# A gated cross-attention and expert layer: a new order up to the first scores, retimed steps, and slot reads ahead of weight reads

## The chip, the cores and the metric

The kernel runs on one core of a Trainium2 chip. The metric is the device time of one execution in microseconds. The core's engines are TensorE (PE in the profile, with its weight loads as PEld), VectorE (DVE), ScalarE (ACT), GpSimd (POOL) and SyncE (SP, which mostly issues DMAs). Each has a queue of its own and works it off in order; they wait for one another by semaphores.

## The reference

Four sequences of 512 tokens with 256 features go through cross-attention with 16 heads of 16 features, and then through a feed-forward layer of 8 experts, of which each token uses one. Cut to what matters:

```python
xn = layernorm(x)
q, k, v = heads(xn @ Wq.T + bq), heads(ctx @ Wk.T + bk), heads(ctx @ Wv.T + bv)
scores = q @ k.T / sqrt(16) + adj
weights = softmax(where(mask == 0, -inf, scores))
x = x + tanh(g_xattn) * ((weights @ v) @ Wo.T + bo)
xn = layernorm(x)
probs = softmax(xn @ gate_w.T); e = argmax(probs)
x = x + tanh(g_ffn) * probs[e] * (relu(xn @ w1[e] + b1[e]) @ w2[e] + b2[e])
```

## The kernel before, in words

The work of a sequence (a "batch" `b` in the code) is 64 tiles: 16 heads by 4 blocks of 128 queries. For a tile TensorE computes the scores (line 911, a bf16 matmul of 512 columns; q and k are split into three bf16 parts each, stacked in `stack`, so that one matmul has the precision of f32). VectorE adds the masked adjacency `adjm` and takes the row's extreme in one instruction (1509). The shift by it is done by POOL (661), and in two of eight tiles, those with `n % 8` 3 and 6, by ScalarE (1204). TensorE transposes the result (921), ScalarE takes the exponential out of PSUM (1179), and TensorE weighs the values with it, a group of eight tiles at a time (933).

These works are a software pipeline written out by hand. Each engine has a function `step(b, n)` for tile `n`, and calls it for `n` from 0 to `LAG` (10) and then, for each sequence, from 10 to 74; steps 64 to 73 of a sequence are the first ten tiles of the next. All other work is hung into steps by tables: `USES` and `LAST_USES` (for the last sequence) say at which step TensorE does a smaller matmul job in one of two PSUM banks: values, the next sequence's transposes and projections, and the tail of the rows (heads, turn, out, normed, gate, rank), the latter for rows of this or the sequence before. Other tables place VectorE's, ScalarE's and POOL's parts: `STATS_STEPS`, `RSTD_STEP` and `NORM_STEPS` the layernorm of x two sequences ahead, `MASK_STEPS` POOL's subtraction of the penalty (590), `ABS_STEPS` and `SHUT_STEPS` ScalarE's making of the penalty from the mask, `SLOT_STEPS` the scatters of routing entries.

Ahead of the first tile each engine has a setup of its own order. SP loads x, Wq, ctx, Wk, the mask, adj, Wv, Wo and small things. TensorE turns Wq and Wk (791), x and ctx (808), projects q and k (814), turns Wv, Wo and the gate's weights (978) and then starts with scores. ScalarE evacuates in the same order, issues five of the DMAs that stack the parts (340; SP issues the others), makes the penalties of all four blocks of rows (1164, 1168) and evacuates Wv, Wo and the gate. VectorE normalizes the x of sequence 0, splits q and k into parts, then takes statistics and the norm (1304) of the x of sequence 1, and starts with tiles. POOL does four masks and the reciprocal root of that norm (542).

Routing: the rank of a token among those of its expert gives it a place, and POOL scatters an entry of 8 bytes per token (token number, weight) into `slot_d` in DRAM (624), 128 tokens per DMA. After three of the four sequences the number of full tiles of 128 tokens per expert is partly known: five "early" expert tiles are computed between the last rows of attention, the other 18, the "late" tiles, in a loop at the end. For an expert tile SP reads its slots (480 early, 500 late) and the expert's `w1`, a megabyte (468 early, 508 late); POOL gathers the tokens' rows by the slots' numbers (640, 720), TensorE transposes them (989, 1065) and does the hidden layer (1001, 1076) and the output layer (1014, 1086); VectorE adds up, POOL scatters the rows to the output (653, 736).

SP's queue at the end of attention holds: wait for the table of experts (`e_eid`), read two `w1`, wait for 7/8 of the scores, read two `w2`, wait for the scatters (`r_scat`), read five slots. At the hand-over: wait for `r_eid`, read two `w1`, wait for `r_scat`, read two slots.

Of the kernel before, what the change touches and what calls it, by code (L numbers as in the profile page):

```python
# [25 lines left out]
def build(nc, x, ctx_in, mask, g_xattn, g_ffn, adj, Wq, bq, Wk, bk, Wv, bv, Wo, bo,  # L26
# [40 lines left out]
    FIRST_ACT = 5  # L67
# [9 lines left out]
    def before(n, bufs):  # L77
# [5 lines left out]
        if n < TILES:  # L83
# [67 lines left out]
    with ExitStack() as st:  # L151
# [14 lines left out]
        wraw = pt_flat[:, 0:4 * EC * E].rearrange("p (w m e) -> p w m e", w=4, m=EC)  # L166
# [22 lines left out]
        zrow = early[0:1, 0:E]  # L189
        gate_r = early[0:X, 2 * E:3 * E]  # L190
# [18 lines left out]

        b2b = maski[:].rearrange("p t s -> p (t s)").bitcast(F32).rearrange("p (x e) -> p x e", x=X)  # L210
# [144 lines left out]
        def _(sp):  # L355
# [27 lines left out]
            for m in range(EC):  # L383
                for g in range(NQ):
                    for t in range(2):
                        sp.wait_ge(s_parts, 2 * m + t + 1)
                        first = m == g == 0 and t == 1
                        stack_in(sp, ds(0, 1), t, g, m, m + 1, range(FIRST_ACT if first else 0, PAIRS),
                                 s_first[m * NQ + g])
# [81 lines left out]
            sp.wait_ge(e_eid, 1)  # L471
            for s in range(2):
# [4 lines left out]
            sp.wait_ge(r_scat, B * (16 * QT))  # L477
            for s in range(EARLY):
                at = sp.value_load(base_i[0:1, s:s + 1], min_val=0, max_val=X * TOK)
                sp.dma_start(slots[:, s], slot_d[ds(at, P), :]).then_inc(e_slots, 16)  # L480
# [47 lines left out]
        def _(po):  # L528
# [75 lines left out]
            for qt in range(QT):  # L604
# [1117 lines left out]
```

## Time and profile before

| | us |
|---|---|
| median of 3 runs | 594.37 (593.92 to 595.9) |
| the profiled execution | 596.28 |
| its span | 594.5 |
| TensorE busy | 522.1 (88%) |
| VectorE, ScalarE, POOL busy | 300.4, 304.8, 303.8 (51% each) |
| idle of TensorE ahead of the late tiles' matmuls (1076, 1086), in total | 0.7 |

The profile shows one execution. A line of the timeline gives the start of an instruction (or of a merged run of them, with their number behind x), its duration, the engine, the line of the kernel, the operation with what it writes and reads, and in brackets how long the engine had been idle and whose event ended that. The chain of waits follows the last instruction back to what released it. TensorE's busy time has modelled ends, so a stretch shown as busy can still hold slack.

### The profile page before, as it was taken

Reading aid. Unit: us, or ns where it says so; the run is one execution under the profiler, and the core shown is the slowest. Engines: PE = TensorE matmul, PEld = TensorE weight load, DVE = VectorE, ACT = ScalarE, POOL = GpSimd, SP = SyncE. Lnnn points to the kernel's source line nnn. Section 1 sums busy time; section 2 is a strip of 40 time slices with the busy share of each in tenths; the row PEclk is TensorE's granted clock in tenths of the full one; section 3 lists DMA queues with packets and bytes.
Section 4 is the critical chain, followed back from the end, with each engine's and each line's share of the span. In section 5 each row is a group of like instructions: output and inputs, shape, how many; then the busy total and the mean of one; then the engine's idle time right before and its main releaser. Section 6 shows DMA issues by size and latency. Waiting matters only on the chain.

```text
span 594.5 us, 13298 instructions
## 1 busy us (share of the span) xinstructions
PE 522.1 (88%) x3962; PEld 398.2 (67%) x4010; DVE 300.4 (51%) x908; ACT 304.8 (51%) x675; POOL 303.8 (51%) x461
## 2 busy tenths in 40 slices
PE   4659998889999799999889998869978999999992
PEld 3247566557566556666657665648867999999991
DVE  2655577876577867667855878804500111111110
ACT  4456677555677555668555666534222333333330
POOL 6163466673466655367465446542424444444440
PEclk9969999999999989999989999989989999999997
DMA  9532514503113742003550074987083655555630
GB/s 296 164 105 96 168 37 158 176 24 107 36 37 131 158 69 72 2 12 113 166 103 2 18 252 139 235 260 287 27 186 103 201 194 194 186 194 193 194 98 0
DMA packets 51390, 77.20 MB, mean 130 GB/s; under 512 B 9944, under 2 KB 34600, under 8 KB 51208
## 3 DMA queue, kind: packets, MB, share of 16 engines
q1 hardware_dynamic: 46840, 67.92, 37.8%
q0 software_dynamic: 4096, 8.29, 4.5%
q8 instruction: 28, 0.46, 0.4%
q14 instruction: 26, 0.21, 0.2%
q10 hardware_dynamic: 400, 0.33, 0.2%
HBM read 52.76 MB, written 7.89 MB: 102 GB/s over the span
## 4 chain that ended last, share of the span: by engine, by line
PE 24%; DMA 16%; issue 8%; DVE 6%; POOL 3%; SPq 2%; ACT 1%; POOLq 1%; another core or an unknown queue 0%; DVEq 0%; ACTq 0%
DMA out_y<-cT,sidx 11%; PE bank L921 6%; PE bank L933 4%; DVE prob L1509 3%; PE bank L1086 2%; PE bank L911 2%; PE bank L1001 2%; PE bank L1076 2%; DMA slots<-slot_d 2%; DMA slot_d<-pair,posi 2%; POOL rows L727 1%; PE bank L814 1%; DMA rows<-xn_d,gidx 1%; PE bank L895 1%; PE bank L1014 1%
## 5 line engine op out<-in xcount | busy, mean ns | idle before, releaser
L1509 DVE CUSTOM_DVE_ANT_0 prob<-bank,adjm 128x512 f32<-128x512 f32 x256 | 172.9, 688 | 87.7 <-issue 51.9
L661 POOL TENSOR_SCALAR prob<-prob,negmax 128x512 f32<-128x512 f32 x192 | 133.7, 701 | 141.9 <-DVE negmax L1509 136.7
L1179 ACT ACTIVATE pt<-bank 128x512 f32<-128x512 f32 x256 | 150.6, 594 | 95.5 <-PE bank L921 88.3
L921 PE MATMUL bank<-ident,prob 128*128 128x128 f32 x1024 | 156.8, 276 | 12.4 <-ACT pt L1179 4.0
L921 PEld LDWEIGHTS bank<-ident,prob 128*128 128x128 f32 x1024 | 126.2, 142 | 47.4 <-issue 16.5
L1236 ACT ACTIVATE adjm<-bank,colsm 128x128 f32<-128x128 f32 x184 | 52.3, 368 | 109.3 <-PE bank L1076 83.5
L911 PE MATMUL bank<-w2s 128*128 128x512 bf16 x209 | 81.3, 390 | 5.3 <-DVE negmax L1509 4.5
L933 PE MATMUL bank<-pt,vals 128*32 128x256 f32 x1024 | 71.5, 400 | 0.7 <-DVE vals L1323 0.5
L1076 PEld LDWEIGHTS bank<-xT,pt 128*128 128x128 f32 x576 | 67.1, 192 | 1.8 <-ACT xT L1230 1.0
L1076 PE MATMUL bank<-xT,pt 128*128 128x128 f32 x576 | 67.3, 275 | 0.7 <-ACT xT L1230 0.7
L1086 PE MATMUL bank<-w2s,adjm 128*128 x288 | 65.2, 379 | 0.0
L1684 DVE TENSOR_TENSOR cT<-bank,maski 128x256 f32<-128x256 f32 x18 | 7.6, 425 | 113.6 <-PE bank L1086 113.6
L1204 ACT ACTIVATE prob<-prob,negmax 128x512 f32<-128x512 f32 x64 | 45.9, 716 | 34.9 <-DVE negmax L1509 34.6
L1086 PEld LDWEIGHTS bank<-w2s,adjm 128*128 128x128 f32 x288 | 53.3, 190 | 6.5
L911 PEld LDWEIGHTS bank<-w2s 128*128 128x128 bf16 x256 | 26.0, 102 | 29.9 <-DVE negmax L1509 14.8
L933 PEld LDWEIGHTS bank<-pt,vals 128*32 128x32 f32 x1024 | 27.6, 112 | 24.5 <-issue 12.4
L624 POOL DMA_INDIRECT slot_d<-pair,posi x20 | 20.8, 1041 | 13.6 <-DVE posi L1432 6.5
L590 POOL TENSOR_TENSOR adjm<-adjr,maski 128x512 f32<-128x512 f32 x16 | 20.4, 1277 | 12.2 <-issue 12.2
L736 POOL DMA_INDIRECT out_y<-cT,sidx x18 | 18.0, 1002 | 15.1 <-DVE cT L1689 10.2
L720 POOL DMA_INDIRECT rows<-xn_d,gidx x18 | 18.0, 1000 | 14.3 <-POOL gidx L718 14.3
L727 POOL DMA_INDIRECT rows<-x_d,xidx x18 | 17.4, 968 | 14.2 <-POOL xidx L725 13.4
L1014 PE MATMUL bank<-w2s,adjm 128*128 x80 | 20.2, 408 | 4.7 <-ACT adjm L1236 4.2
(190 smaller groups left out, 583.8 us busy)
## 6 DMA issues: line engine op xcount, KB each, us to landing
pt<-in_L_ffn_w SPq DMA_DIRECT2D x20, 1024.0 KB, 6.9
w2s<-parts SPq DMA_DIRECT2D x96, 128.0 KB
w2s<-in_L_ffn_w SPq DMA_DIRECT2D x8, 1024.0 KB
maski<-in_mask_Bx1xSxS_ik SPq DMA_DIRECT2D x4, 1024.0 KB, 5.3
w2s<-parts SPq DMA_DIRECT2D x59, 64.0 KB, 2.1
xres<-in_x SPq DMA_DIRECT2D x18, 128.0 KB, 2.2
x_d<-rows SPq DMA_DIRECT2D x18, 128.0 KB
xn_d<-rows SPq DMA_DIRECT2D x18, 128.0 KB
```

The lines of the kernel that those rows point to most:

```text
L661: po.tensor_scalar(prob[:, m], prob[:, m], -1.0, negmax[:, m:m + 1], ALU.mult, ALU.add).then_inc(s_shpool, 1)
L727: po.indirect_dma_start(rows[:, v, 0:E], None, x1_d, bass.IndirectOffsetOnAxis(ap=xidx[:, v:v + 1], axis=0)).then_inc(f_x1[v], 16)
L911: pe.matmul(sc_bank[m][:], q, k, start=True, stop=True).then_inc(s_score, 1)
L921: mm = pe.transpose(tr_bank[n % NTB][:, c * P:(c + 1) * P], prob[:, n % TILES % NB, c * P:(c + 1) * P], ident[:])
L933: mm = pe.matmul(pv_bank[32 * j:32 * j + 32, (g % 2) * HALF:(g % 2 + 1) * HALF], vals[:, c, hg * HG + j, :], pt[:, g % 2, c, j, :], start= ...
L1014: mm = pe.matmul(early_y_bank(s), hT[:, u, c], w, start=c == 0, stop=c == FC - 1)
L1076: mm = pe.matmul(h_bank(u, c), w1s[:, v, k, c * P:(c + 1) * P], xgT[:, u, k], start=k == 0, stop=k == EC - 1)
L1086: mm = pe.matmul(y_bank(u), hT[:, u, c], w2s[:, ds(e, 1), c, :].rearrange("p x e -> p (x e)"), start=c == 0, stop=c == FC - 1)
L1179: act.activation(pt[:, g % 2, :, j, q2 * P:(q2 + 1) * P], tr_bank[c % NTB][:].rearrange("p (c q) -> p c q", c=QT), ACT.Exp).then_inc(s_cac ...
L1204: act.activation(prob[:, m], prob[:, m], ACT.Identity, scale=-1.0, bias=negmax[:, m:m + 1]).then_inc(s_shact, 1)
L1236: act.activation(hT[:, u, c], h_bank(u, c), ACT.Relu, bias=b1c[:, ds(e * FC + c, 1)]).then_inc(f_hT, 1)
L1509: ve.tensor_tensor_reduce(out=prob[:, m % NB], in0=sc_bank[m % NS][:], in1=adjm[:, qt], scale=-1.0, scalar=BIG, op0=ALU.add, op1=ALU.min, ...
```

## The change

Up to the first scores: TensorE gets filler matmuls at four places; ScalarE makes the first two penalties between its evacuations and the other two behind 8 more DMA issues that it takes over from SP; Wv, Wo and the gate are turned and evacuated in steps 2, 4 and 6 of the first tiles; VectorE does x's norm of sequence 1 in steps 2 to 5 instead of ahead of step 0; POOL does two masks instead of four there. The raw weights lie in the other half of `pt`, and two small buffers move out of `prob`.

```diff
+            def keep_busy(n):
+                for _ in range(n):
+                    pe.matmul(bank[0][:, 0:2 * P], ones[:], ident[:].bitcast(BF16), start=True, stop=True)
+            keep_busy(15)
             turn_w(0, setup_at("Wq"))
+            keep_busy(16)
             turn_w(1, setup_at("Wk"))
...
+            keep_busy(8)
             for j, (n, what, k) in enumerate(NEXT_USES):
...
-            turn_w(2, setup_at("Wv"))
-            turn_w(3, setup_at("Wo"))
...
+            pe.wait_ge(s_parts, 2)
+            keep_busy(46)
             for n in range(LAG):
                 step(0, n, USES)
+                if n == WV_STEP:
+                    turn_w(2, setup_at("Wv"))
+                if n == WO_STEP:
+                    turn_w(3, setup_at("Wo"))
...
```

```diff
-    FIRST_ACT = 5
+    FIRST_ACT = (5, PAIRS, 0, 0)
...
             for j, (n, what, k) in enumerate(NEXT_USES):
                 next_use(0, first_next(j), what, k, 0)
-            act.wait_ge(s_parts, 2)
-            stack_in(act, ds(0, 1), 1, 0, 0, 1, range(FIRST_ACT), s_first[0])
-            for qt in range(QT):
+                if (what, k) == ("next ctx", 1):
+                    take_abs(0, 0)
+                    shut_out(0, 0)
+                if (what, k) == ("next k", 0):
+                    take_abs(0, 1)
+                    shut_out(0, 1)
+                if (what, k) == ("next q", 1):
+                    act.wait_ge(s_parts, 2)
+                    stack_in(act, ds(0, 1), 1, 0, 0, 1, range(FIRST_ACT[0]), s_first[0])
+            stack_in(act, ds(0, 1), 1, 1, 0, 1, range(FIRST_ACT[1]), s_first[1])
+            for qt in range(QT // 2, QT):
                 take_abs(0, qt)
                 shut_out(0, qt)
...
-            for t in range(QT):
-                norm(1, t)
+            for n in range(LAG):
+                step(0, n, USES)
+                if n in FIRST_NORM_STEPS:
+                    norm(1, FIRST_NORM_STEPS.index(n))
```

In the steps: the lower two masks of a sequence are done by POOL in its own steps 13 and 15 instead of steps 67 and 69 of the sequence before; other tables are shifted by a step or two.

```diff
-                  + [(45, "heads", 2), (46, "heads", 3), (49, "turn", 2), (52, "turn", 3), (53, "out", 2),
-                     (56, "out", 3), (60, "normed", 2), (62, "gate", (2,)), (63, "normed", 3),
-                     (65, "gate", (3,))], key=lambda use: use[0])
+                  + [(45, "heads", 2), (46, "heads", 3), (50, "turn", 2), (52, "turn", 3), (53, "out", 2),
+                     (56, "out", 3), (61, "normed", 2), (63, "gate", (2,)), (64, "normed", 3),
+                     (66, "gate", (3,))], key=lambda use: use[0])
-    ROW_STEPS = ({36: 0, 39: 1, 59: 2, 62: 3}, {25: 0, 27: 1, 57: 2, 59: 3})
-    SHIFT_STEP, EXP_STEP, PICK_STEPS = (45, 33), (47, 34), ((48, 49, 50), (35, 36, 37))
-    STATS_STEPS, RSTD_STEP, NORM_STEPS = (60, 61, 64, 65), 66, (68, 69, 70, 71)
+    ROW_STEPS = ({36: 0, 39: 1, 59: 2, 63: 3}, {25: 0, 27: 1, 57: 2, 59: 3})
+    SHIFT_STEP, EXP_STEP, PICK_STEPS = (45, 33), (46, 34), ((47, 48, 49), (35, 36, 37))
+    STATS_STEPS, RSTD_STEP, NORM_STEPS = (61, 62, 64, 65), 66, (67, 69, 71, 73)
-    SLOT_STEPS, SCATTERED_STEP = ((53, 54, 55, 57), (41, 43, 45, 47)), (72, 60)
-    TABLE_STEPS = tuple(range(41, 53))
+    SLOT_STEPS, SCATTERED_STEP = ((53, 55, 57, 59), (41, 43, 45, 47)), (72, 60)
+    TABLE_STEPS = (41, 42, 43, 44, 45, 48, 49, 50, 51, 52, 57, 58)
+    INDEX_STEP = TILES - 2
-    MASK_STEPS = {42: 0, 44: 1, 67: 2, 69: 3}
+    MASK_STEPS, LATE_MASK_STEPS = {42: 0, 44: 1}, {13: 2, 15: 3}
```

At the end of attention and at the hand-over: slots are read ahead of weights, POOL takes the slot numbers at step 62, the last weighing stands ahead of the first expert tile, and the fourth early scatter behind the first late gathers.

```diff
             sp.wait_ge(e_eid, 1)
+            sp.wait_ge(r_scat, B * (16 * QT))
+            for s in range(EARLY):
+                at = sp.value_load(base_i[0:1, s:s + 1], min_val=0, max_val=X * TOK)
+                sp.dma_start(slots[:, s], slot_d[ds(at, P), :]).then_inc(e_slots, 16)
             for s in range(2):
                 early_w1(s)
...
             sp.wait_ge(r_eid, 1)
-            for v in range(2):
-                load_w1(v, v)
             sp.wait_ge(r_scat, (B + 1) * (16 * QT))
             for v in range(2):
                 load_slots(v, v)
+            for v in range(2):
+                load_w1(v, v)
...
+            for c in range(QT):
+                weigh(B - 1, GROUPS - 1, c)
             pe.wait_ge(s_masked, B * TILES)
             pe.wait_ge(e_eid, 1)
             early_turn(0)
-            for c in range(QT):
-                weigh(B - 1, GROUPS - 1, c)
...
             early_scatter(2)
-            early_scatter(3)
...
             for v in range(2):
                 gather_x(v, 0, v)
+            early_scatter(3)
             early_scatter(4)
```

## Rows read from the trace of the kernel before

**Rows 1.** Timeline of the start: start, duration in us, engine, line, operation, [idle before <-releaser].

```profile
10.74 1.94 PE L808 MATMUL bank<-ident,xin 128*128 128x128 f32 x8 [0.77 <-ACT wT L1112]
...
14.63 3.10 PE L814 MATMUL bank<-xT,wT 128*128 128x512 f32 x4
...
17.57 1.88 PE L814 MATMUL bank<-cT,wT 128*128 128x512 f32 x4
...
20.55 19.83 SPq L340 DMA_DIRECT2D w2s<-parts  x31
...
23.45 3.24 ACTq L340 DMA_DIRECT2D w2s<-parts  x5
...
32.63 0.35 PE L978 MATMUL bank<-ident,prob 8*128 8x8 f32 x2 [6.40 <-ACT wT L1106]
...
33.31 1.06 PE L911 MATMUL bank<-w2s 128*128 128x512 bf16 x2 [0.33 <-issue]
...
34.82 1.38 DVE L1304 TENSOR_SCALAR xin<-xin,mv,rstd 128x256 f32<-128x256 f32 x4 [5.59 <-POOL rstd L542]
...
36.12 0.68 DVE L1509 CUSTOM_DVE_ANT_0 prob<-bank,adjm 128x512 f32<-128x512 f32 x1
...
38.68 0.72 ACT L1204 ACTIVATE prob<-prob,negmax 128x512 f32<-128x512 f32 x1 [5.39 <-DVE negmax L1509]
```

**Rows 2.** Timeline, a score matmul and the transposes behind it.

```profile
41.08 0.38 PE L911 MATMUL bank<-w2s 128*128 128x512 bf16 x1
...
41.30 0.60 PE L921 MATMUL bank<-ident,prob 128*128 128x128 f32 x4
```

**Rows 3.** Busy us by stretch: length, PE, PEld, DVE, ACT, POOL, clock, DMA, GB/s.

```profile
123.40:134.50 11.10, 9.41 (x81) 6.11 (x81) 9.58 (x26) 7.04 (x14) 7.31 (x10) 1.00 0.00 1
...
307.90:316.00 8.10, 7.63 (x75) 5.21 (x75) 5.38 (x18) 6.22 (x12) 6.26 (x8) 1.00 0.03 7
```

**Rows 4.** Timeline, VectorE's norm of x at a seam.

```profile
129.36 1.36 DVE L1304 TENSOR_SCALAR xin<-xin,mv,rstd 128x256 f32<-128x256 f32 x1 [1.10 <-POOL rstd L542]
```

**Rows 5.** Waits of TensorE, 36 to 391 us: us in total, times, longest.

```profile
PE bank L900 <- DVE rows L1375: 4.4, 5, 1.3
...
PE bank L861 <- DVE onehot L1414: 3.7, 3, 1.2
```

**Rows 6.** Timeline of the end of attention.

```profile
368.90 1.01 POOL L624 DMA_INDIRECT slot_d<-pair,posi  x1 [0.16 <-issue]
...
380.66 7.31 SPq L480 DMA_DIRECT2D slots<-slot_d  x5
...
390.54 1.25 ACT L1179 ACTIVATE pt<-bank 128x512 f32<-128x512 f32 x2
```

**Rows 7.** Chain of waits, 355 to 470 us: start, us, what held the chain.

```profile
387.62 3.44 DMA slots<-slot_d
...
392.28 3.10 DMA parts<-xn_d,eidx
...
395.92 3.51 PE bank L933 x32
...
428.26 10.62 DMA slot_d<-pair,posi
...
439.62 7.25 DMA slots<-slot_d
...
452.19 3.83 PE bank L1076 x32
```

**Rows 8.** Timeline of the hand-over to the late tiles.

```profile
436.00 2.17 ACT L1236 ACTIVATE adjm<-bank,colsm 128x128 f32<-128x128 f32 x8 [11.20 <-remote]
...
445.42 3.62 PE L1014 MATMUL bank<-w2s,adjm 128*128 x16
```

**Rows 9.** DMA issues on the page: count, KB each, median us to landing.

```profile
pt<-in_L_ffn_w SPq DMA_DIRECT2D x20, 1024.0 KB, 6.9
...
w2s<-parts SPq DMA_DIRECT2D x59, 64.0 KB, 2.1
```

More of the change, by code:

```diff
@@ L386, in _ @@
                         sp.wait_ge(s_parts, 2 * m + t + 1)
-                        first = m == g == 0 and t == 1
-                        stack_in(sp, ds(0, 1), t, g, m, m + 1, range(FIRST_ACT if first else 0, PAIRS),
+                        stack_in(sp, ds(0, 1), t, g, m, m + 1, range(FIRST_ACT[m * NQ + g] if t == 1 else 0, PAIRS),
                                  s_first[m * NQ + g])
@@ L476, in _ @@
                 load_w2(e)
[L477 to L480, printed above, removed]
             tail_pair(last, last * QT, 2, last * QT + 2)
@@ L603, in _ @@
             po.wait_ge(s_adj, 16)
-            for qt in range(QT):
+            for qt in range(QT // 2):
                 mask(0, qt)
@@ L670, in step @@
                     slots_written(b)
+                if n in LATE_MASK_STEPS:
+                    if b > 0 and LATE_MASK_STEPS[n] == QT // 2:
+                        wait_apart(po, s_masked, b * TILES)
+                    mask(b, LATE_MASK_STEPS[n])
                 if last:
+                    if n == INDEX_STEP:
+                        early_index()
                     return
@@ L972, in _ @@
                 next_rest(0, first_next(j), what, k)
-            turn_w(2, setup_at("Wv"))
-            turn_w(3, setup_at("Wo"))
-            pe.wait_ge(s_gatew, 16)
-            o = bank_free(0, setup_at("gate"))
-            for k in range(EC):
-                mm = pe.transpose(o[:, k * X:(k + 1) * X], gate_r[:, k * P:(k + 1) * P], ident[0:X, 0:X])
-            mm.then_inc(s_m, 1)
+            pe.wait_ge(s_parts, 2)
+            keep_busy(46)
             pe.wait_ge(t_ones, 2)
@@ L982, in _ @@
                 step(0, n, USES)
+                if n == WV_STEP:
+                    turn_w(2, setup_at("Wv"))
+                if n == WO_STEP:
+                    turn_w(3, setup_at("Wo"))
+                if n == GATE_STEP:
+                    pe.wait_ge(s_gatew, 16)
+                    o = bank_free(0, setup_at("gate"))
+                    for k in range(EC):
+                        mm = pe.transpose(o[:, k * X:(k + 1) * X], gate_r[:, k * P:(k + 1) * P], ident[0:X, 0:X])
+                    mm.then_inc(s_m, 1)
             for b in range(B - 1):
@@ L1205, in step @@
                                    bias=negmax[:, m:m + 1]).then_inc(s_shact, 1)
+            act.wait_ge(s_half, 2)
             for j, (n, what, k) in enumerate(NEXT_USES):
                 next_use(0, first_next(j), what, k, 0)
[L1209 to L1212 removed]
+                if (what, k) == ("next ctx", 1):
[9 more added lines that the diff above has]
+            for qt in range(QT // 2, QT):
                 take_abs(0, qt)
                 shut_out(0, qt)
[L1215 to L1222 removed]
             for n in range(LAG):
                 step(0, n, USES)
+                if n == WV_STEP:
+                    turned_w(2, setup_at("Wv"))
+                if n == WO_STEP:
+                    turned_w(3, setup_at("Wo"))
+                if n == GATE_STEP:
+                    gate = setup_at("gate")
+                    act.wait_ge(s_m, ready(0, gate))
+                    act.activation(gateT[:].rearrange("p k x -> p (k x)"), sp_bank[gate % 2][:, 0:EC * X],
+                                   ACT.Copy).then_inc(s_md[gate % 2], 1)
+                    act.wait_ge(s_bcast, 64)
+                    act.activation(tg[:], gr[:], ACT.Tanh).then_inc(s_tg, 1)
             for b in range(B - 1):
@@ L1592, in _ @@
             ve.sem_inc(s_osb, 2)
-            for n in range(LAG):
-                step(0, n, USES)
             for b in range(B - 1):
```

27 lines of the change are left out of this document (8 added, 19 removed).

## The prediction, made before the change was run

> **What bounds the kernel now.** TensorE works through most of the span and the other engines about half of it, so what counts is where TensorE doesn't work, or works slowly. I read the timeline of the start, then the busy time of single stretches, then what TensorE waited for, then the chain of waits that ended last. They show four places.
>
> The start. TensorE transposes x from 10.74 us at 1.94 us per eight transposes and projects q in 3.10 us; the k projection right behind takes 1.88 [rows 1], and later four transposes take 0.60 [rows 2]. So it works at the 1.2 GHz level up to about 17.5, whatever the clock row of the page reads there, and at 2.4 GHz after it had worked from 10.74 on without a gap of a microsecond. Then it stands 6.40 us ahead of the gate's transposes, because ScalarE evacuates Wv and Wo behind four masks; VectorE stands 5.59 us for the second sequence's norm of x, which it does ahead of its first tile. The first masked tile is at 36.12, and the two scores ahead of it ran at the half clock again [rows 1].
>
> The seams between sequences. Eight tiles take 11.10 us where the second sequence begins and 8.10 where the last does [rows 3]. The first has the norm of x in it, with VectorE waiting 1.10 us for the reciprocal root [rows 4]; the other has not. TensorE also waits for rank's one-hot (3.7 us in 3 times) and for normed rows (4.4 us in 5) [rows 5].
>
> The end of attention. The last exponentials end at 391.79, but the slot numbers of the first expert tiles are read only from 380.66 to 387.97 [rows 6] and landed 3.44 us after the last issue; the gather behind them takes 3.10; and TensorE, which has that tile's transposes ahead of the last weighing, starts the weighing at 395.92 [rows 7].
>
> The hand-over to the late expert tiles. The last slot scatter is seen landed 10.62 us after its issue, the slot reads take 7.25 us behind two megabytes of weights issued before them, and the late loop starts at 452.19 [rows 7]. ScalarE stood 11.20 us up to 436.00 in that stretch, for something that the trace can't name [rows 8]. From 452.19 on TensorE has its next matmul ready each time, so a microsecond won before that point is won at the end.
>
> **The change part by part.** *Fillers.* 85 matmuls of 256 bf16 columns are added (15, 16, 8, 46). The trace of before has none. A score matmul of 512 such columns lets the next instruction start 0.22 us later at the full clock (41.08 to 41.30 [rows 2]); two of them took 1.06 us at the half clock [rows 1]. So a filler costs between 0.11 and 0.27 us. Covers: TensorE has nothing to do for some 3.5 us until Wq, 2 until Wk, under 1 until x is normed, 6.5 from the last projection to the first scores, 13 in all, against 9.4 us at 0.11 and 23 at 0.27. I take 0.27 for the first 15 (under their cover) and 0.11 behind them: nothing lost. What they buy: q at 1.88 instead of 3.10 and, twice, eight transposes at 1.20 instead of 1.94, 2.7 us together; ScalarE's evacuations take part of it back: 2 us (bounds 0 and 2.7).
>
> *Order up to the first scores.* SP's stack issues begin 2 us earlier, at 18.5 instead of 20.55. Eleven stand ahead of the first scores, 0.65 us each by ScalarE's five in 3.24 [rows 1], and 2.1 to land [rows 9]: 27.8. ScalarE's five no longer stand behind its second evacuation of k (0.7): 20.7 to 23.9, with a new wait for VectorE's parts at their head; behind them stand that evacuation (24.6), and behind it VectorE's last split, three instructions of 0.7 by its tile's 0.68 (26.7). Then ScalarE issues eight more (5.2, to 29.8), does masks 2 and 3, four activations at the 0.72 of its shift (32.7), evacuates Wv (0.7), and reaches its first shift at 33.4 instead of 38.68 [rows 1]. VectorE needs the statistics of x, at about twice the norm's 1.38, and no longer the norm: tile 0 at 29.4 instead of 36.12, with the norm between tiles 2 and 5. So -6.7 on VectorE and -5.3 on ScalarE, which then also evacuates Wo and the gate among its first exponentials. With the clock up from the first score on I take -6, bounds -3 (no clock won) and -7.
>
> *Retimed steps.* The masks of the lower half leave the seam (steps 67, 69) for steps 13 and 15, where TensorE computes values and POOL has room; the slot scatters spread to 53, 55, 57, 59; rank's inputs come a step earlier, normed rows a step later, x's norm goes to 67, 69, 71, 73. If that took TensorE's waits in three seams (3 x 2.1) and all of the 3.0 us by which a seam with x's norm is longer (twice), it would win 12.3. But the norm stays, and at step 67 VectorE asks for the root a tile earlier, so its wait of 1.10 can grow by one tile's 0.7. I take a third, -4, bounds +1.5 and -9. SP's next mask load moves ten steps back with the masks; nothing needs it for ten steps more. In the last sequence six steps of the expert table come later: the same work on VectorE, at 0; its result is some 1.5 us later, for which only SP waits.
>
> *Slot reads ahead of weights, end of attention.* SP now waits for the last slot scatter (issued at 368.90 [rows 6]), reads five slots, then loads weights. At the 10.62 us of the other scatter the reads run from 379.5 to 386.8 and land at 390 at the latest. POOL takes the numbers at step 62; behind that wait stands its shift of the last tile, for which TensorE waits: 0 to 1 us late. The gather lands at about 393; the weighing, now ahead of that tile's transposes, starts with the end of the exponentials: 391.9 instead of 395.92, -4 (bounds -2.5 and -5). Late next are the weights: issued at 387, 6.9 us to land [rows 9], 394 for a first use near 395.
>
> *The same at the hand-over.* All of it arrives 4 us earlier. With a landing of 10.62 us the scatter is done at 434.9 and the reads at 439, at the 3.44 us of the other reads; the old distance from there to the loop, 5.3 us (446.87 to 452.19), gives 444.2. Weights issued at 437 land at 443.9. TensorE ends the early tiles at 449.04 - 4 = 445.0 [rows 8] if ScalarE's stall stays, and 1.5 us later the loop starts: 446.5, 1.7 us beyond the inherited 4. Without the stall it is 444.2, that is 4; and if the scatter lands in 4 us where no weights run beside it, 440.7, that is 7.5. I take 4, as the stall lies in the stretch that the weight loads filled (bounds 1.5 and 7.5). The fourth early scatter, moved behind the gathers, lands in time in which POOL waits.
>
> The Trainium skill (DMA: Bandwidth & Descriptors, Specifications) says that writes below 512 bytes become read-modify-writes; a slot entry has 8 bytes. By that rule the 10.62 us are the scatter's own, whatever stands beside it: the sum would be 2.5 us less, and that is the second rival.
>
> Sum: -6 - 4 - 4 - 4 = -18. The profiled execution took 596.28 us (span 594.5), so 578.3; the median of the runs lies 1.9 below it: 576.4, say 576.
>
> **The rivals.** *More* (25%): the scatter lands in 4 us, and the seams give 7: -6 - 7 - 4 - 7.5 = -24.5, about 570. For it: the 10.62 us, the 7.25 us and the stall coincide with the weight loads. Against: no row names the cause.
>
> *The scatter is slow by itself* (20%): reads wait for it as before, and ScalarE's stall stays: the hand-over gives 1.5, and the sum is -15.5, about 579. For it: the last megabytes were issued 3 us after it, and yet it took 7 more.
>
> *Half clock* (11%): fillers at 0.27 cost 10 us more than their cover in a start that wins 6 otherwise, or TensorE drops between them: the start gives 0, the rest as forecast less a little, -10, about 584. Against: TensorE rose to the full clock in the old start too.
>
> *The order does nothing* (5%): transfers and ScalarE's thirteen issues set the first scores, weights instead of slots the first expert tile: -2 at each end, about 592.
>
> *Slower* (4%): fillers stand in TensorE's queue ahead of real work. If one costs what a score does at the half clock, 0.53, 85 cost 45 us against 13 of cover: 32 lost against 18 won, about 608. It decides from (13 + 18)/85 = 0.36 us a filler; against it stand the 0.22 us of 512 columns.
>
> **How the numbers follow.** Forecast 35%, rivals 25, 20, 11, 5 and 4. The likeliest is 576. The range goes from 566 (the first rival with the seams at their bound) to 587 (beyond the half clock). What differs by under 0.3% (1.8 us) can't be told from no change: faster 0.93, same 0.03 (the far side of the fourth rival), slower 0.04.
>
> **What would show it.** Right: q's projection at 1.9 us, the first masked tile at 29 to 30, ScalarE's first shift near 33; under 10 us per eight tiles in seams with x's norm; no gap of TensorE between the last exponentials and the weighing; the loop's first tile 16 to 20 us before 452.19. Wrong: scores that wait for fillers, a longer wait for the root at step 67, TensorE waiting for weights at the first early tile, a slot scatter that takes 10 us with nothing beside it.

## The result, and the profile after

| | before | changed |
|---|---|---|
| median of the runs, us | 594.88 (593.92 to 595.9, 4 runs) | 587.48 (586.97 to 589.63, 4 runs) |
| profiled execution / its span, us | 596.28 / 594.5 | 587.11 / 585.3 |

The change makes the kernel faster by 1.1%: the ratio is 0.9892, with a 95% interval from 0.9854 to 0.993. Timed again beside other kernels (e14 below) it was 0.9818 (0.9774 to 0.9861), at 583.01 us. I had forecast 576 and 566 to 587; 587.48 lies just outside, on the slow side, and 583.01 inside. About half of the 18 us came: 9.2 between the two profiled spans.

Where they came, by the two profiled executions (lead of the changed kernel over the one before; forecast and measured are both sums up to that point):

| point | before, us | changed, us | lead forecast | lead measured |
|---|---|---|---|---|
| first masked tile | 36.12 | 31.51 | 6.7 | 4.6 |
| first masked tile of sequence 2 | 123.47 | 119.47 | 7.3 (a third of the seams' 4 in it) | 4.0 |
| first masked tile of sequence 4 | 307.94 | 296.74 | 10 | 11.2 |
| last masked tile | 387.06 | 377.01 | 10 | 10.05 |
| second early tile's hidden block | 405.87 | 397.35 | 14 | 8.5 |
| first late tile | 452.19 | 441.17 | 18 | 11.0 |
| end of the span | 594.5 | 585.3 | 18 | 9.2 |

Up to the last masked tile the sum holds to 0.1 us, but by luck: its two terms miss by 3.4 us each, in opposite directions. Then the lead shrinks where it should have grown by 4.

The timeline of the changed kernel's start (columns as in [rows 1], to whose lines these answer):

```profile
10.27 1.06 PE L819 MATMUL bank<-ident,xin 128*128 128x128 f32 x8
...
13.27 1.96 PE L825 MATMUL bank<-xT,wT 128*128 128x512 f32 x4 [0.17 <-ACTq L1152]
...
18.35 21.62 SPq L342 DMA_DIRECT2D w2s<-parts  x32
...
21.42 4.77 ACTq L342 DMA_DIRECT2D w2s<-parts  x5
...
26.23 0.69 ACT L1160 ACTIVATE parts<-bank,colsm 128x512 bf16<-128x512 f32 x1 [6.65 <-issue]
...
31.51 0.69 DVE L1537 CUSTOM_DVE_ANT_0 prob<-bank,adjm 128x512 f32<-128x512 f32 x1
...
34.63 0.72 ACT L1221 ACTIVATE prob<-prob,negmax 128x512 f32<-128x512 f32 x1
```

TensorE is as fast as forecast (1.06 and 1.96 instead of 1.94 and 3.10), and SP's issues begin at 18.35. But ScalarE's five issues take 4.77 us, 0.95 each, where [rows 1] had five in 3.24. The second evacuation of k, behind them, starts at 26.23; VectorE's last split waits for it, and x's statistics for that.

The end of attention, from three timelines of the changed kernel (GpSimd's last gather, TensorE, ScalarE); it answers to [rows 6] and to the weighing in [rows 7]:

```profile
385.20 0.95 POOL L647 DMA_INDIRECT xT<-x_d,eidx  x1 [0.30 <-issue]
```

```profile
381.79 1.93 PE L944 MATMUL bank<-pt,vals 128*32 128x256 f32 x32 [0.69 <-ACT pt L1196]
385.60 0.41 PE L1006 MATMUL bank<-ident,parts 128*128 128x128 f32 x2 [1.88 <-issue]
```

```profile
387.52 0.38 ACT L1277 ACTIVATE o_sb<-bank 128x256 f32<-128x256 f32 x1 [5.78 <-remote]
387.80 0.38 ACT L1258 ACTIVATE xT<-bank 128x256 f32<-128x256 f32 x1
```

The weighing starts at 381.79 instead of 395.92: the 10 inherited and the 4 of this step are there. It ends by 383.72. ScalarE's copy of its result, which waits for nothing else, starts 3.8 us later, and the profile finds no releaser ("remote": the signal came long after its sender's last instruction). TensorE's first hidden block waits for ScalarE until 388.32.

The kernel before, in the same place (GpSimd, TensorE, ScalarE):

```profile
398.69 0.95 POOL L647 DMA_INDIRECT xT<-x_d,eidx  x1 [0.30 <-issue]
```

```profile
395.51 0.41 PE L989 MATMUL bank<-ident,parts 128*128 128x128 f32 x2 [4.36 <-DMA parts<-xn_d,eidx]
395.85 3.58 PE L933 MATMUL bank<-pt,vals 128*32 128x256 f32 x32
399.37 2.05 PE L1001 MATMUL bank<-xT,adjr 128*128 128x128 f32 x16
```

```profile
395.96 0.38 ACT L1230 ACTIVATE xT<-bank 128x256 f32<-128x256 f32 x1 [4.17 <-PE bank L989]
400.87 0.38 ACT L1250 ACTIVATE o_sb<-bank 128x256 f32<-128x256 f32 x1 [4.52 <-PE bank L933]
```

There ScalarE copied the turned rows (xT) first and o_sb behind them, so the hidden block followed the weighing at once and did not wait for o_sb. The change swaps these two copies on ScalarE as it does the two jobs on TensorE: whatever holds o_sb now holds xT and the hidden block too.

The hand-over, ScalarE and TensorE, for [rows 8] and the last line of [rows 7]:

```profile
427.41 2.17 ACT L1264 ACTIVATE adjm<-bank,colsm 128x128 f32<-128x128 f32 x8 [11.13 <-remote]
```

```profile
419.91 3.73 PE L1018 MATMUL bank<-xT,pt 128*128 128x128 f32 x32
...
428.02 5.36 PE L1031 MATMUL bank<-w2s,adjm 128*128 x16 [4.16 <-ACT adjm L1264]
...
441.17 3.84 PE L1093 MATMUL bank<-xT,pt 128*128 128x128 f32 x32 [0.54 <-issue]
```

The same again: half of the fourth hidden block is done at 421.86, and ScalarE takes it at 427.41.

### The profile page after: what moved, and what is told of

The parts are those of the page before. It is cut to its first block, busy times and chain, and to the rows that moved or that the text cites. A ratio compares the mean times of both kernels' runs of the same rounds, so it can differ in the third digit from the quotient of the medians.

```text
span 585.3 us, 13467 instructions
## 1 busy us (share of the span) xinstructions
PE 528.0 (90%) x4046; PEld 406.7 (69%) x4095; DVE 299.7 (51%) x908; ACT 304.6 (52%) x675; POOL 304.2 (52%) x461
## 4 chain that ended last, share of the span: by engine, by line
PE 51%; DMA 13%; DVE 10%; issue 9%; ACT 4%; SPq 4%; another core or an unknown queue 3%; POOL 3%; POOLq 1%; ACTq 1%; DVEq 0%
PE bank L932 13%; DMA out_y<-cT,sidx 10%; PE bank L944 7%; PE bank L922 6%; DVE prob L1537 5%; PE bank L825 4%; SPq L342 3%; PE bank L1093 3%; PE bank L1103 3%; PE bank L1018 3%; PE bank L1031 3%; PE bank L860 2%; PE bank L906 2%; ACT pt L1196 2%
## 5 line engine op out<-in xcount | busy, mean ns | idle before, releaser
L922 PE MATMUL bank<-w2s 128*128 128x512 bf16 x208 | 80.0, 385 | 10.8 <-DVE negmax L1537 6.3
L944 PE MATMUL bank<-pt,vals 128*32 128x256 f32 x1024 | 68.3, 385 | 1.4 <-ACT pt L1196 0.7
L728 POOL COPY xidx<-slots 128x1 int32 (+1 forms) x18 | 3.3, 184 | 35.2 <-DMA out_y<-cT,sidx 30.6
```

What stands on the lines that cost most here:

```text
L922: pe.matmul(sc_bank[m][:], q, k, start=True, stop=True).then_inc(s_score, 1)
L944: mm = pe.matmul(pv_bank[32 * j:32 * j + 32, (g % 2) * HALF:(g % 2 + 1) * HALF], vals[:, c, hg * HG + j, :], pt[:, g % 2, c, j, :], start= ...
```

## The experiments

Each is an edit of the changed kernel. Runs of one kernel timed beside each other lie up to 7.1 us apart (590.6 to 597.71, the kernel before in e14's rounds), so the first thirteen are read in their traces, not by their times; the last three were timed.

**Is it the traffic?** e1 reads two weight blocks ahead of the slots; e2 also holds the last four back.

```
e1:  wait e_eid
    +early_w1(0); early_w1(1)
     wait r_scat; five slot reads
    -early_w1(0); early_w1(1)
     wait 7/8 of the scores; w2 blocks 4, 6
e2: as e1, and w2 blocks 4 to 7 behind the wait for s_pv
```

> SP reads the first two early weight blocks (2 of the 4 MB that ran in the changed kernel from 370 to 387 us) before the five slot reads instead of behind them; all else as changed. Theory 'crowded queues' (the gather of the first early rows landed late, and ScalarE's last copy of o_sb stood 5.78 us, because 4 MB of weights filled the DMA engines just then): the gather issued at 378.8 lands some 2 to 3 us earlier, ScalarE's stall falls from 5.78 to under 3 us, the first hidden matmul comes 2 to 3 us earlier against the last masked tile than the 11.3 us of the changed kernel, and the run ends near 584 us. Rival 'a stall of ScalarE's own': the 5.8 us stay, whatever the traffic, and so does the end at 587.

> As the one before, and besides the four late expert blocks w2 (4 MB) are issued only once the last weighted values are there, so that between 376 and 383 us hardly any weights are on the way. 'Crowded queues': gather lands about 3 us after its issue, ScalarE's stall is gone or under 1 us, first hidden matmul at most 7 us after the last masked tile (11.3 in the changed kernel), end near 582 us, unless the first y product then waits for w2 (landing after 397), which would show as a wait before it. Rival 'a stall of ScalarE's own': stall still 5 to 6 us, first hidden no earlier.

Measured in e2 (TensorE, then ScalarE):

```profile
383.33 0.44 PE L1004 MATMUL bank<-ident,parts 128*128 128x128 f32 x2
387.76 3.47 PE L1016 MATMUL bank<-xT,adjr 128*128 128x128 f32 x16 [3.99 <-ACT xT L1256]
```

```profile
386.96 0.38 ACT L1275 ACTIVATE o_sb<-bank 128x256 f32<-128x256 f32 x1 [5.54 <-remote]
```

Half of the theory stands: without the weights the gathered rows are there when the weighing ends (no wait ahead of 383.33; 1.88 in the changed kernel). But ScalarE's stall is 5.64 us in e1 and 5.54 in e2. It isn't the traffic. e2 also pays: its first y product waits for w2. The single times were 583.59 and 587.10.

**Is it the small scatters, or a place in ScalarE's program?**

```
e3: -posi = posf + dead[b]
    +posi = posf + dead[0 if b == B else b]   (dead[0] = 1e6)
e4: +64 x ScalarE wait_ge(s_half, 2), at its start
```

> The routing entries of the last 512 rows are not written: their destinations are put out of bounds, so their four scatters into the slot table are dropped (part of the result is left out), all else as changed. Theory 'small writes hinder the reads behind them': the slot reads no longer wait to about 430 us for the scatters (issued by 419.7; landing 9.8 us later in the changed kernel) but come at about 422, ScalarE's 11.1 us stall before the fourth hidden block shrinks to 5.5 us (the wait for TensorE that is left), and the late loop starts 5 to 8 us earlier, end near 580 us. Rival 'ScalarE stalls by itself': the scatter's landing falls but ScalarE still starts the fourth block at 427, and the late loop gains at most 2 us.

> 64 more waits (already satisfied) at the start of ScalarE's program, where it stands idle for the first 10 us, so that every later instruction of ScalarE lies 64 places on; all else as changed. Theory 'a place in ScalarE's program' (the two stalls of 5.8 and 11.1 us come where a block of its instructions has to be read in): the stalls move to another instruction or change by more than 2 us each. Rival 'what goes on around it' (traffic, the scatters): both stalls stay at the same two instructions with 5.8 and 11.1 us, and the time stays at 587.

In e3 the slot reads start at 424.59 instead of 430.23, and the first late gather, on GpSimd, comes 5.7 us earlier than in the changed kernel (433.08); yet ScalarE is held for longer:

```profile
427.41 1.01 POOL L723 DMA_INDIRECT rows<-xn_d,gidx  x1 [0.83 <-issue]
```

```profile
428.33 2.18 ACT L1264 ACTIVATE adjm<-bank,colsm 128x128 f32<-128x128 f32 x8 [11.79 <-remote]
```

So the writes do cost the reads behind them some 5 us (e3's reads start 4.6 us after the last scatter's issue, the changed kernel's 10.5), and they are not what holds ScalarE; the late loop doesn't start earlier (443.5), and e3 took 590.75. In e4 both stalls stay at the same instructions (5.6 and 10.3 us): no place in the program. (It took 582.49 against 587.48 for a kernel that does the same work, so 5 us between single runs mean nothing.)

What all these kernels share shows when ScalarE's start is set beside GpSimd's. In the ten kernels run that keep the six gathers back to back, and in the changed one, o_sb starts 1.12 to 1.38 us after the end of the sixth issue (385.20 + 0.95 = 386.15, and 387.52). That gave the next theory. By itself the count proves little: in these eleven the weighing's end lies as constant ahead of o_sb (3.56 to 3.81 us). The kernel before tells the two apart: there the series ends only 0.2 us after the weighing (399.64 and 399.43), and o_sb comes 1.23 us after the series, 1.44 after the weighing (400.87).

**Is it GpSimd's series of indirect DMAs?**

```
e5:  early_normed(0); early_normed(1)
    +wait f_xgT >= 1
     early_x(0)
    +wait f_hT >= FC/2
     early_normed(2)
    +wait f_hT >= FC
     early_x(1); early_x(2)
e6:  to_slots(0..3)
    -early_scatter(0); early_scatter(1); early_x(4); early_scatter(2)
    +wait f_hT >= 4*FC
    +early_scatter(0); early_x(4)
     first late gathers
    -early_scatter(3); early_scatter(4)
    +early_scatter(1..4)
```

> At the end of attention GpSimd no longer issues its six row gathers back to back (378.8 to 386.2 us in the changed kernel): two come as before, the third once ScalarE has copied the first turned rows, the fourth and the last two after each half of the first hidden block; all else as changed. In four kernels so far, TensorE's last weighing (ended by 383.7) was seen by ScalarE only 1.1 to 1.35 us after the last of these issues ended, whatever the weights and scatters did. Theory 'held signals' (while GpSimd issues indirect DMAs back to back, the signal that TensorE is done does not get through): ScalarE's last o_sb comes within 0.7 us of the weighing's end (3.8 in the changed kernel), the first hidden matmul 3 to 4 us earlier against the last masked tile, and the run ends 3 to 4 us earlier, near 583. Rival 'ScalarE or TensorE stalls by itself at the end of attention': o_sb still some 5.5 us after ScalarE's last exp, and the gathers that are now later cost 1 to 3 us.

> At the hand-over GpSimd issues four slot scatters as before, but the four indirect DMAs that followed them back to back (scatters of finished rows 0 to 2, a row gather; 421.0 to 426.1 us in the changed kernel) wait: one scatter and the gather until ScalarE is through the fourth hidden block, the other scatters until behind the late loop's first gathers. 'Held signals': TensorE's fourth hidden block, done half by half at 421.9 and 423.6, is seen by ScalarE within 0.7 us (5.5 late in the changed kernel), the product behind it starts 4 to 5 us earlier, and the late loop starts 2 to 4 us earlier, then held by the slot reads and gathers; end near 584. Rival 'the slot scatters hinder what reads behind them': the 11 us of ScalarE stay, since the four slot scatters stay; the scatters that now come later cost the late loop 1 us or more.

e5, ScalarE and TensorE:

```profile
386.09 0.38 ACT L1280 ACTIVATE o_sb<-bank 128x256 f32<-128x256 f32 x1 [2.05 <-PE bank L947]
389.05 0.38 ACT L1261 ACTIVATE xT<-bank 128x256 f32<-128x256 f32 x1 [2.58 <-PE bank L1009]
```

```profile
388.60 0.41 PE L1009 MATMUL bank<-ident,parts 128*128 128x128 f32 x2 [2.58 <-DMA parts<-xn_d,eidx]
```

The nameless stall is gone: o_sb starts 0.1 us after the weighing (384.09 + 1.93), and its releaser is TensorE. The first two gathers are still back to back here, ahead of the weighing's end, so it is the later four that held it. My 3 to 4 us didn't come, because the gather, landing beside the weights, is late next (2.58); the run took 589.78. Two holds lay on top of each other, and e2 and e5 had each taken away one. e6, ScalarE and TensorE:

```profile
420.57 1.14 ACT L1263 ACTIVATE adjm<-bank,colsm 128x128 f32<-128x128 f32 x4 [5.71 <-PE bank L1017]
...
430.28 2.18 ACT L1263 ACTIVATE adjm<-bank,colsm 128x128 f32<-128x128 f32 x8 [6.51 <-PE bank L1017]
```

```profile
438.74 6.17 PE L1092 MATMUL bank<-xT,pt 128*128 128x128 f32 x32 [3.91 <-DMA pt<-in_L_ffn_w]
```

The fourth block is seen 0.14 us after its half is done (5.56 in the changed kernel), as forecast. But the fifth is seen late (430.28), and the loop then waits 3.91 for its weights; from the third hidden block to the loop e6 takes 33.0 us, against 34.05 in the changed kernel's first trace and 33.0 in e14's. Nothing won (587.27).

**Both holds at once, and the hand-over again.**

```
e9:  e1 and e5 together
e10: -wait r_scat; two slot reads; load_w1(0); load_w1(1)
     +load_w1(0); load_w1(1); wait r_scat; two slot reads
     early_scatter(0) ahead of the slot scatters, early_x(4) behind
     them, early_scatter(1..4) behind the first late gathers
e11: e9, e10 and e8 (below) together
```

> The two edits at the end of attention that were tried apart, together: two weight blocks before the slot reads (so that the first gather lands in about 3 us, as it did with that edit) and GpSimd's gathers no longer back to back (so that ScalarE saw the weighing's end at once, as it did with that edit). Theory 'held signals and crowded queues, each enough by itself to hold the first hidden block': last masked tile to first hidden matmul 7.5 to 8.5 us (11.3 in the changed kernel, 10.2 to 11.3 with one edit alone), third hidden block 3 to 5 us earlier, end 580 to 583. Rival 'something else of 5 us sits there': still 10 us or more.

> At the hand-over: of the four indirect DMAs behind the slot scatters one stays (the row gather), one scatter goes before the slot scatters, the others behind the late loop's first gathers; and SP reads the late loop's first two weight blocks before it waits for the slot scatters (the change had put the slot reads ahead of them). Theory 'held signals': the fourth hidden block is seen within 1.5 us of its end (5.5 us late in the changed kernel), and, as the weights are there by 430, the late loop starts 20 to 22 us after the fourth product of the early rows is issued... in time: at 434 to 437 us, 4 to 6 us earlier than the 441.2 of the changed kernel; end 580 to 583. Rival 'weights beside the scatters are worse' (the reason for the change's order): slots are seen 3 us or more later than 429 to 432, and the late loop starts no earlier.

> All edits that shortened their stretch, together: k's second half before ScalarE's issues at the start, weights before slots and spread gathers at the end of attention, the new order at the hand-over. If the stretches add (start 2 us, end of attention 3 to 4, hand-over 4 to 6): end 10 us below the changed kernel, 575 to 578. If the late loop gives part of it back through its gathers and scatters, 578 to 582.

e9, ScalarE and TensorE:

```profile
382.16 0.38 ACT L1280 ACTIVATE o_sb<-bank 128x256 f32<-128x256 f32 x1 [2.05 <-PE bank L947]
```

```profile
382.02 0.44 PE L1009 MATMUL bank<-ident,parts 128*128 128x128 f32 x2
383.02 2.02 PE L1021 MATMUL bank<-xT,adjr 128*128 128x128 f32 x16 [0.56 <-ACT xT L1261]
```

With both gone, the first hidden block starts 8.0 us after the last masked tile's start (375.00; 11.3 in the changed kernel) and runs its 16 matmuls in 2.02 us instead of 3.75. That is the forecast, at its middle; the third hidden block comes 5.9 us earlier against that tile (3 to 5 forecast), and the single run took 576.26 us (580 to 583 forecast). In e10 the first half of the theory holds: with one indirect DMA behind the slot scatters, and that one's issue ended at 421.37, the fourth hidden block is seen at 422.62, 1.3 us after its half. It fails on the side of the slots: GpSimd's copy of their numbers waits

```profile
435.26 0.18 POOL L719 COPY gidx<-slots 128x1 int32<-128x1 int32 x1 [13.89 <-DMA slots<-slot_d]
```

to 435.26 instead of 432.06. The slot reads are issued as long after the last scatter as in the changed kernel (10.4 and 10.5 us), but their data comes 5.7 us later instead of 1.8, with the weights (issued at 422.32) ahead of them. The rival of that experiment is right, and so is the change: slots first. The loop starts at 440.41, the run took 590.53. e11 carries e10 with it: 580.23, more than e9 alone.

**The other parts: slot steps, k first, no fillers.**

```
e7:  -SLOT_STEPS 53, 55, 57, 59   +53, 54, 55, 57
e8:  ScalarE: stack issues (5) behind the evacuation of k's second half
e12: keep_busy(n) does nothing
```

> The four slot scatters of each of the first three sequences go back to steps 53, 54, 55 and 57 of the unchanged kernel (changed: 53, 55, 57 and 59); all else as changed. 'Held signals': scatters closer together hold TensorE's signals for longer at a time, so tiles 48 to 64 of sequences 1 and 2 go from 20.5 to 21.2 us back to 22.5 to 25, and the fourth sequence starts 3 to 8 us later. Rival: the gain of the retimed steps is that of the masks that left steps 67 and 69, and of the steps around them; then the tiles 48 to 64 stay within 1 us and so does the end.

> ScalarE takes the second half of k out of its bank before its five stack issues, not behind them (26.2 us in the changed kernel); all else as changed. Theory 'ScalarE's issues are in the way' (each took 0.95 us where I had 0.65): k's second half is out at 22 to 24 us, VectorE's splits and x's statistics of the next sequence end 2 to 3 us earlier, and the first masked tile comes at 29 to 30 instead of 31.5 us. Rival: the five stack issues that now come 1.5 to 2 us later hold the first score, which then comes at 30 or later, and the first masked tile stays at 31 to 32; tile 16 likewise, and the end within 1 us.

> None of TensorE's 85 filler matmuls; all else as changed. My theory of the start (fillers buy the full clock for turns and projections of q and k, about 2 us up to the first scores): TensorE's granted clock is at half up to its first long run of work, weight turns and projections take up to twice as long, and the first masked tile comes 1.5 to 3 us later than 31.5. Rival: TensorE is not what the first scores wait for (ScalarE's and VectorE's chain is), and the first masked tile stays at 31 to 32, tile 16 at 39 to 40.

e7: tiles 56 to 64 of sequences 1, 2 and 3 take 11.75, 12.38 and 11.72 us; in the changed kernel 11.20, 10.88 and 10.41. That is 0.6 to 1.5 each, toward the first theory and less than it said. In sequence 2 it shows nothing: the kernels that keep the changed steps spread from 10.35 to 13.16 there. In sequence 3 the same kernels lie between 10.39 and 10.43, so there the 1.3 us are the scatters' spacing (the single run took 590.72 us). The rest of what the retimed steps won isn't.

e8, ScalarE and VectorE:

```profile
21.40 0.69 ACT L1160 ACTIVATE parts<-bank,colsm 128x512 bf16<-128x512 f32 x1 [1.91 <-PE bank L825]
21.41 9.55 ACTq L342 DMA_DIRECT2D w2s<-parts  x13
```

```profile
28.90 0.69 DVE L1536 CUSTOM_DVE_ANT_0 prob<-bank,adjm 128x512 f32<-128x512 f32 x1 [0.93 <-remote]
```

The evacuation comes at 21.40 and the first masked tile at 28.90: the issues were in the way. By the seventeenth tile it is 51.38, within the 51.27 to 53.14 of the kernels that left the start alone. The two later kernels with this edit have 50.50 (e11) and 52.30 (e16): most of it is given back (583.43 us).

e12, TensorE:

```profile
10.52 1.94 PE L819 MATMUL bank<-ident,xin 128*128 128x128 f32 x8 [0.77 <-ACT wT L1129]
...
14.44 1.95 PE L825 MATMUL bank<-xT,wT 128*128 128x512 f32 x4
```

And its ScalarE:

```profile
22.20 3.25 ACTq L342 DMA_DIRECT2D w2s<-parts  x5
```

Without fillers x's turns run at the half-clock duration (1.94), and q starts 1.2 us later; but the first masked tile comes at 30.77 and the seventeenth at 51.85. The rival is right, but for its number at tile 16: TensorE is not what the first scores wait for (585.40 us). And the fillers have a price that I had not looked for: without them ScalarE's five issues take 3.25 us, as in the kernel before (3.24), and in the thirteen kernels that have these five issues beside the 46 fillers 3.80 to 4.97. The eight issues behind, mostly past the fillers' end, take 5.12 to 5.40 in all fourteen, 0.64 to 0.68 each.

**A longer series, and what is worth timing.**

```
e13:  six gathers, then
     +two gathers of rows into eout[2], eout[3], and a wait for them
e14: the changed kernel   e15: e9 again   e16: e9 and e8
```

> Two more indirect row gathers (of rows that are read anyway, into a buffer that is free then) behind the six that GpSimd issues back to back at the end of attention, 1.25 us each as the others; all else as changed. Theory 'held signals': ScalarE's last o_sb comes 1.0 to 1.4 us after the end of the eighth issue, not the sixth, so its stall behind the last exp grows from 5.6 or 5.8 us (five kernels) to 8.0 to 8.4, and the first hidden block comes 2.5 us later. Rival 'a stall of another cause that happens to end there': the stall stays between 5.4 and 6.0 us.

e13, ScalarE:

```profile
388.48 0.38 ACT L1282 ACTIVATE o_sb<-bank 128x256 f32<-128x256 f32 x1 [7.04 <-remote]
389.89 0.38 ACT L1263 ACTIVATE xT<-bank 128x256 f32<-128x256 f32 x1 [1.03 <-remote]
```

The series ends 2.2 us later (387.40 + 0.95 = 388.35). o_sb is held 1.3 us longer, not 2.5: its signal came through 0.13 after the eighth issue, and the next one, for the turned rows, 1.4 later still. The first hidden block starts 9.0 us after the last exponentials, against 6.6: 2.4 later, where 2.5 was forecast. The stall of 7.04 us lies between the theory's 8.0 to 8.4 and the rival's 6.0, so the rule of a constant distance is too simple; but a stall of another cause would not have followed the series (586.67 us).

> The changed kernel itself, as the measure for the two that follow: 0.985 to 0.993 of the kernel before, as it was.

> The kernel of e9 again, timed: two weight blocks before the slot reads, and the six gathers no longer back to back. If what its one profile showed holds (end of attention 4 us shorter, third hidden block 3.8 us earlier against the last masked tile), it is 4 to 7 us faster than the changed kernel timed beside it; ratio to the kernel before 0.975 to 0.983. If the one run was a lucky one, 2 us or less.

> The same, and ScalarE takes k's second half out before its five stack issues. 'Issues in the way': the first masked tile comes 2 us earlier and 1 to 2 us of it reach the end, so 1 to 2 us faster than the kernel with the gap alone. Rival 'given back before tile 16' (its one profile had the first tile 2 us earlier and tile 64 no more than 0.5 us): within 0.7 us of it.

| | median, us (6 runs) | ratio to before | 95% interval |
|---|---|---|---|
| e14, the changed kernel | 583.01 (581.8 to 585.39) | 0.9818 | 0.9774 to 0.9861 |
| e15, gap cleared | 579.57 (576.29 to 580.93) | 0.9747 | 0.9703 to 0.979 |
| e16, and k first | 578.66 (575.82 to 580.11) | 0.9742 | 0.9697 to 0.9787 |

(Before, beside them: 593.71, 590.6 to 597.71 in 11 runs.) e14 is faster than the 0.985 to 0.993 that I had expected from the first timing. All runs of e15 lie below all of e14, 3.4 us by the medians: a kernel better than both. It is a little under the 4 that I had asked for. What k first adds, 0.9 us, is inside both intervals.

## Why the prediction was wrong, step by step

*The step that failed: slot reads ahead of weights, end of attention* (forecast -4, bounds -2.5 and -5). Its first half came to the microsecond: the weighing starts with the end of the exponentials. What follows it lost 5.5 us, so that the second early tile's hidden block has 1.5 us less of the lead than the last masked tile. I had named the weights as late next, issued at 387, or 377 with the inherited 10 us. They were issued from 370.32 on, and 4 MB of them ran beside the gather. That alone cost little, since TensorE had the rows at 385.60 (e2: 383.33). What set the end was a wait that I priced at nothing: TensorE's signal to ScalarE, which came after GpSimd's six gathers. Before the change the weighing ran beside them too (395.85 to 399.43), ended with them, and the hidden block did not wait for o_sb, whose copy stood behind xT's. Now the weighing ends 2.4 us ahead of the sixth issue's end, and o_sb's copy stands ahead of xT's. e5 (hold gone), e13 (hold follows the series) and e9, e15 (3.4 us with both holds gone) show the hold. What the swap of the two copies adds is not shown: no run puts xT's copy first again.

*Fillers* (nothing lost, 2 us bought, inside the next step). TensorE's own queue lost nothing: 46 take 5.20 us, 0.11 each. But they cost ScalarE's five issues some 1.5 us (4.77 instead of e12's 3.25), on the chain to the first masked tile. What is left, by e12, is nothing that can be told at the first or the seventeenth tile.

*Order up to the first scores* (-6, bounds -3 and -7). The first masked tile gains 4.6 and the seventeenth 2.6 (52.58 instead of 55.22): the second step below its bound. The mis-sized term up to the first tile is ScalarE's five issues, 0.95 us each and not 0.65, with k's evacuation behind them (e8). Another 2.0 us go between the first and the seventeenth tile, where Wv, Wo and the norm now stand. The half clock is back there from the third tile's score on: TensorE stands 2.89 us for VectorE's first tile, and the granted clock is 0.51 from 33 to 39, the level that the kernel before had there (0.50). I had taken it as up; what it costs was not tried by itself.

```profile
33.00:39.00 6.00, 5.58 (x23) 4.13 (x23) 5.02 (x14) 4.46 (x9) 3.50 (x6) 0.51 0.33 109
```

(Busy us by stretch in the changed kernel; the columns of [rows 3], the 0.51 is the clock.)

*Retimed steps* (-4, bounds +1.5 and -9). By the tiles' starts the three seams and what lies ahead of them won 8.6 us from the seventeenth tile of sequence 1 to the first of sequence 4, and the last sequence gave 1.15 back: -7.4 in all. I looked at the seams. Eight tiles there take 9.5 instead of 11.0, but the eight behind them 12.63 instead of 11.46; the two masks went from the first eight (129.29 and 132.19 in the kernel before) to the second (138.56 and 140.92), and the sixteen tiles together won 0.3 us a seam. The gain lies in tiles 48 to 64 of each sequence (20.4 instead of 24.4 us in the third), where no mask stood. There the slot scatters stand apart, which is 1.3 us of the 4.0 in the third (e7), and the work on the rows has other steps; which of those won the rest is not shown.

*The same at the hand-over* (-4, bounds 1.5 and 7.5): 2.5, in the bounds and between my lower cases of 1.5 and 4. Stall and slow scatter both stayed: the last scatter is issued at 419.73, the slot reads behind it at 430.23, with no weights beside it. That is the second rival, "the scatter is slow by itself", in its place, though its 579 missed too. It is not slow everywhere: at the end of attention, where the four scatters are issued 2 to 3.5 us apart, the reads start 6.9 us after the last (357.74 and 364.68), and not the 10.62 that I had taken. The Trainium skill (DMA: Bandwidth & Descriptors, Specifications) says that below 512 bytes a transfer is done by read-modify-write; the trace agrees that it is the writes, since without them the reads start 5.6 us earlier (e3), and doesn't show why.

*Late loop* (0): 1.8 longer. Kernels that have the same late loop took 142.1 (e12) to 145.3 us (e5) for it; 144.1 and the 142.3 of before are inside that spread, so this isn't a step of the change.

The slower rival, fillers at 0.36 us and more, is out. Of the rivals, none named a hold of a signal. Three of the prediction's sums don't come out of their own terms: the bound of 7.5 for the hand-over (a scatter that lands in 4 us gives 437.7 by the distances named, not 440.7), the first rival with the seams at their bound (568, not 566), and 2 us won at each of two ends (590, not 592). None of them moves the forecast.

Open: late waits of the hand-over don't all fit the rule of the series. In e6 the first half of the fifth hidden block is done at about 427.7 (a half takes some 1.9 us from 425.73), and it is seen at 430.28, 3.5 us after GpSimd's last issue ended (425.75 + 1.00). It ends 1.1 us after the first slot read is issued (429.16), so the small writes may hold signals too; no experiment separates this. In e9 the fourth block's half, done at about 413.9, is seen before the series is over:

```profile
417.17 1.00 POOL L653 DMA_INDIRECT out_y<-cT,eidx  x1 [0.30 <-issue]
```

```profile
417.96 1.14 ACT L1267 ACTIVATE adjm<-bank,colsm 128x128 f32<-128x128 f32 x4 [9.62 <-remote]
```

And not every signal is held while a series runs: in the kernel before, xT's copy at 395.96 starts 0.04 us after the transposes it waits for, between the third and the fourth gather, and the changed kernel's exponentials at 379.73 and 380.49 come on time beside the first two. What decides which signal is held, by what path, and whether the issues do it or the transfers that they start, is not shown; nor by what path the fillers slow ScalarE's issues.

## What to carry to other kernels

When you move work to an earlier time, list what now runs beside it, and don't price at nothing a wait that the old order covered. A wait whose releaser the profile can't name, and whose length doesn't change, wants a look at every engine's timeline for what ends a constant time ahead of it, in several kernels; then lengthen that thing and see whether the wait follows. A constant distance alone is no proof, since in kernels of one kind many things keep theirs. Where two holds lie on top of each other, each edit alone shows nothing: try both together before you drop the theory.

## What the runs showed of the hardware that I had not expected

- When GpSimd issued six indirect DMAs of rows back to back (0.95 us each, 0.30 apart) at the end of attention, TensorE's signal that the weighing was done reached ScalarE only 1.12 to 1.38 us after the last issue, in eleven kernels and in the one before the change; with the last four issued later it took 0.1 us (e5). At the hand-over it came up to 5.6 us late. Other signals got through during such a series.
- Five DMA issues on ScalarE took 3.24 and 3.25 us in the two kernels without filler matmuls (the one before and e12), and 3.80 to 4.97 in thirteen kernels with 46 fillers on TensorE beside them; all beside SP's own issues.
- Clearing the gap after the weighing also kept the clock: the first hidden half took 2.02 us in e9, at a granted clock of 1.00 (383 to 385), and 3.75 in the changed kernel, at 0.50 (388.3 to 392.1), behind a stretch of 4.6 us in which TensorE worked for 0.4.
